# Splitting x in the first chunk of a counted graph sum: subtractions on VectorE, doubling on ScalarE, high parts in 16 bits

### Which function is being tuned?

```python
# N = 6250 nodes, E = 206250 edges sorted by dst (each node's self loop among them), 96 features
def mean_agg(x):
    return segment_sum(x[src], dst, N) * inv_deg
neigh1 = mean_agg(x); neigh2 = mean_agg(neigh1)
x = layernorm(x + 0.5 * neigh1 + 0.5 * neigh2)
# gated messages over the edges (x[src], edge_attr), summed by dst, then an update and two layernorms
x = layernorm(x + L1_gnn(x, src, dst, edge_attr))
```

### What does the change do?

GpSimd's two subtractions for each piece go to VectorE, `rest` of piece q behind the masks of group q of chunk 0 and `bottom` one group later. ScalarE makes all tops ahead of the chunk and each `mid` ahead of a group's evacuation in chunk 0. The doubling of x goes from GpSimd to ScalarE, one piece ahead of each evacuation of chunk 2. The rounded high part is written straight into the f16 tile; the copy to it is gone, and the `low` and `key` operations read f16.

```diff
 # gpsimd
-            rest_of_x(0)
-            for c in range(NC):
-                if c + 1 < NC:
-                    rest_of_x(c + 1)
-                bottom_of_x(c)
-            pool.wait_ge(split1.bottom, NC)
-            for c in range(NC):
-                nc.gpsimd.tensor_tensor(x_of(c), x_of(c), x_of(c), ALU.add).then_inc(s_twice, 1)
 # scalar
-            top_of_x(0)
             for c in range(NC):
-                if c + 1 < NC:
-                    top_of_x(c + 1)
-                mid_of_x(c)
+                top_of_x(c)
+            def twice_x(c):
+                nc.scalar.activation(x_of(c), x_of(c), ACT.Copy, scale=2.0).then_inc(s_twice, 1)
 # scalar, keep_counts
                 for q in range(CP):
+                    if is_first(c) and q < NC:
+                        mid_of_x(q)
+                    if isinstance(c, int) and c == 2 and q < NC:
+                        if q == 0:
+                            act.wait_ge(split1.bottom, NC)
+                        twice_x(q)
 # vector, before chunk 0
-            step(nc.vector.tensor_scalar(high_f, scaled, WHOLE, -WHOLE, ALU.add, ALU.add))
-            nc.vector.tensor_copy(high[:, 0:NQ * QT], high_f)
-            nc.vector.scalar_tensor_tensor(out=low[:, 0:NQ * QT], in0=high_f, scalar=-float(P), in1=src_f[:, 0:NQ * QT],
+            step(nc.vector.tensor_scalar(high[:, 0:NQ * QT], scaled, WHOLE, -WHOLE, ALU.add, ALU.add))
+            nc.vector.scalar_tensor_tensor(out=low[:, 0:NQ * QT], in0=high[:, 0:NQ * QT], scalar=-float(P), in1=src_f[:, 0:NQ * QT],
 ...
-            step(nc.vector.tensor_tensor(key[:, counted_tiles], high_f[:, counted_tiles], dst_scaled[:, counted_tiles],
+            step(nc.vector.tensor_tensor(key[:, counted_tiles], high[:, counted_tiles], dst_scaled[:, counted_tiles],
 # vector
+            def rest_of_x(c):
+                dve.wait_ge(split1.top, c + 1)
+                if c >= 2:
+                    dve.wait_ge(split1.bottom, c - 1)
+                nc.vector.tensor_tensor(rests[c % 2][:, :, :], x_of(c), x3_of(c, 0), ALU.subtract).then_inc(split1.rest, 1)
+            def bottom_of_x(c):
+                dve.wait_ge(split1.mid, c + 1)
+                nc.vector.tensor_tensor(x3_of(c, 2), rests[c % 2][:, :, :], x3_of(c, 1), ALU.subtract)\
+                    .then_inc(split1.bottom, 1)
 # vector, count_chunk, behind the masks of group q
+                    if is_first(c):
+                        if q < NC:
+                            rest_of_x(q)
+                        if q >= 1:
+                            bottom_of_x(q - 1)
```

More of the change, by code:

```diff
@@ L1238, in _ @@
             scaled = dst_i.bitcast(F32)[:, 0:NQ * QT]
-            high_f = src_rows_wide[:, 0:NQ * QT]
             step(nc.vector.tensor_scalar(scaled, src_f[:, 0:NQ * QT], P / 2 + 0.5, 1.0 / P, ALU.add, ALU.mult))
-            step(nc.vector.tensor_scalar(high_f, scaled, WHOLE, -WHOLE, ALU.add, ALU.add))
-            nc.vector.tensor_copy(high[:, 0:NQ * QT], high_f)
-            nc.vector.scalar_tensor_tensor(out=low[:, 0:NQ * QT], in0=high_f, scalar=-float(P), in1=src_f[:, 0:NQ * QT],
+            step(nc.vector.tensor_scalar(high[:, 0:NQ * QT], scaled, WHOLE, -WHOLE, ALU.add, ALU.add))
+            nc.vector.scalar_tensor_tensor(out=low[:, 0:NQ * QT], in0=high[:, 0:NQ * QT], scalar=-float(P), in1=src_f[:, 0:NQ * QT],
                                            op0=ALU.mult, op1=ALU.add)
             counted_tiles = slice(GTILES, NQ * QT)
-            step(nc.vector.tensor_tensor(key[:, counted_tiles], high_f[:, counted_tiles], dst_scaled[:, counted_tiles],
+            step(nc.vector.tensor_tensor(key[:, counted_tiles], high[:, counted_tiles], dst_scaled[:, counted_tiles],
                                          ALU.add))
```

### What does the profiler show before the change?

One profiled execution on the slowest core, in us unless ns is written; L12 is line 12 of the kernel. 1 busy time (PEld: TensorE's weight loads), 2 busy tenths in 40 slices (PEclk: granted clock), 3 DMA queues, 4 the chain that ended last, 5 costly groups with the idle time before them and its releaser, 6 DMA issues. The chain is left out here.

```text
span 3364.3 us, 53382 instructions
## 1 busy us (share of the span) xinstructions
PE 2497.6 (74%) x15525; PEld 2118.3 (63%) x15526; DVE 2074.7 (62%) x4655; ACT 837.4 (25%) x1135; POOL 2270.4 (67%) x2262
## 2 busy tenths in 40 slices
PE   4999999998999956666666666666666666666665
PEld 3777777777777746666565665656656566665653
DVE  9999999985333365555555555555555555555557
ACT  4555555541000021121211212121121211212111
POOL 5666566405777527777777777777777777777755
PEclk7999999999999977777777767777677777777777
DMA  6544444417878623333333333333333333333321
GB/s 154 173 159 167 167 170 159 154 59 257 282 268 279 210 73 92 91 94 91 93 92 92 93 91 93 92 92 92 92 93 91 93 92 91 93 92 93 91 70 29
DMA packets 206842, 416.29 MB, mean 124 GB/s; under 512 B 76543, under 2 KB 158016, under 8 KB 193482
## 3 DMA queue, kind: packets, MB, share of 16 engines
q0 software_dynamic: 105024, 201.96, 23.3%
q1 hardware_dynamic: 101770, 213.75, 18.1%
HBM read 317.44 MB, written 98.09 MB: 124 GB/s over the span
## 5 line engine op out<-in xcount | busy, mean ns | idle before, releaser
L660 POOL DMA_INDIRECT room<-hidden_table,idx x1612 | 1525.8, 947 | 505.3 <-issue 490.8
L963 PE MATMUL psum<-w_edge_sb,ea_sb 128*128 128x192 f32 x3232 | 1000.5, 496 | 525.6 <-DVE room L1677 524.2
L963 PEld LDWEIGHTS psum<-w_edge_sb,ea_sb 128*128 128x128 f32 x3232 | 923.3, 308 | 554.3 <-DVE room L1677 538.3
L1677 DVE TENSOR_TENSOR room<-room,psum 128x768 f32<-128x768 f32 x404 | 367.5, 951 | 662.8 <-DMA room<-hidden_table,idx 652.1
L760 PE MATMUL psum<-x,room 128*128 128x291 bf16 (+1 forms) x5488 | 763.7, 288 | 6.0 <-DVE x L1467 6.0
L620 POOL DMA_INDIRECT room<-x_table,row_index x480 | 537.1, 1119 | 288.4 <-issue 157.1
L1102 ACT ACTIVATE room<-room 128x768 f32<-128x768 f32 x404 | 340.6, 843 | 1402.1 <-DVE room L1677 1397.9
L760 PEld LDWEIGHTS psum<-x,room 128*128 128x128 f16 x5488 | 533.7, 97 | 163.4 <-DVE x L1467 7.3
L944 PEld LDWEIGHTS psum<-room 128*97 128x97 f32 x3224 | 296.2, 168 | 265.5 <-issue 206.1
L944 PE MATMUL psum<-room 128*97 128x64 f32 x3224 | 319.4, 253 | 193.5 <-DVE room L1698 193.5
L1064 ACT CAST room<-psum 128x784 f16<-128x784 f32 x448 | 361.8, 812 | 338.3 <-PE psum L753 337.8
(11 more groups left out here) (206 smaller groups left out, 1156.1 us busy)
## 6 DMA issues: line engine op xcount, KB each, us to landing
counts<-room SPq DMA_DIRECT2D x52, 1568.0 KB, 5.2
room<-counts SPq DMA_DIRECT2D x52, 1568.0 KB
ea_sb<-in_ea SPq DMA_DIRECT2D x202, 128.0 KB, 2.3
room<-hidden_table,idx POOLq DMA_INDIRECT x1612
room<-x_table,row_index POOLq DMA_INDIRECT x480
hidden_table<-room SPq DMA_DIRECT2D x7, 672.0 KB, 3.5
x_table<-x SPq DMA_DIRECT2D x1, 3601.5 KB, 23.5
x_table<-x SPq DMA_DIRECT2D x7, 514.5 KB, 5.3
```

The source lines that it names most:

```text
L660: pool.indirect_dma_start(hid[:, k, t, 0:D2], None, hidden_table, bass.IndirectOffsetOnAxis(ap=idx[:, k, t:t + 1].bitcast(U32), axis=0),). ...
L963: mm = nc.tensor.matmul(pre_ps[h][:, t, :], ea_sb[:, k, h * P:h * P + P], w_edge_sb[:, t, :], start=True, stop=True)
L1677: nc.vector.tensor_tensor(part, part, pre_ps[h], ALU.add).then_inc(pre_added, 1)
```

### How long did it take before?

| what | value |
|---|---|
| median time | 3368.4 us |
| profiled execution, time and span | 3366.09 us, 3364.3 us |
| busy over the span: PE, DVE, ACT, POOL | 74%, 62%, 25%, 67% |
| 29.1 to 45.0 us, of 15.9: PE, DVE, POOL busy; TensorE clock | 4.08, 15.82, 15.33; 0.50 |
| 45.0 to 62.0 us, of 17.0: PE, DVE, POOL busy; TensorE clock | 6.07, 16.72, 9.94; 0.50 |
| 62.0 to 80.0 us, of 18.0: PE, DVE busy; TensorE clock | 15.32, 17.10; 0.87 |
| 80.0 to 120.0 us, of 40.0: PE, DVE busy; TensorE clock | 40.00, 38.90; 1.00 |
| VectorE's key copies and `find_places` in chunk 0 | 52.50 to 58.37 us |
| store of the table of x issued; first and eighth gather start | 45.25; 69.60, 79.07 us |
| TensorE's period for one group in chunks 1 to 3, ScalarE's evacuation in it | 1.47 us, 0.81 us |
| ScalarE's cast of one piece of x (128x672) | 0.75 us |

### Did it help?

Run time went up by 0.98%.

The kernel with the change takes 3401.86 us (median of four, 3401.41 to 3402.94) against 3368.06 us before (median of four). The ratio is 1.0098, 95% interval 1.0086 to 1.0111: 33.8 us slower, where 9 us faster was forecast. The profiled execution has a span of 3400.1 us against 3364.3 us.

A forecast was written before the change was run, and what follows sets the result against it. VectorE was taken to set the pace through chunk 0, TensorE to be always busy from 80 us. Chunk 1 some 10 us sooner, less 1 us for TensorE's clock, gave 9 us less: 3359.2 us, range 3354.5 to 3364.0.

The forecast's parts named there:

- VectorE is slow in chunk 0 because GpSimd works beside it: Up to chunk 0's end: six `okey` masks take 7.35 us beside GpSimd, 1.58 us once GpSimd is silent.
- The strongest way to the other side: Chunk 0: VectorE's slowness mostly not GpSimd's doing; 12.0 us added, about 2 taken away, about 3378 us; no separate chance.
- The first mask of chunk 0 moves to 24.8 us, and chunk 1 starts at 51.3: VectorE ahead of chunk 1: first mask from 30.24 to about 24.8 us, chunk 0 26.5 us long, chunk 1 some 10 sooner.
- The 14 subtractions: New on VectorE in chunk 0: 0.86 us each by the second split's same operation, 12.0 us together.
- TensorE enters chunk 1 at half clock, 1 us lost: Start of chunk 1: TensorE, fed thinly by chunk 0, may enter at half clock, put at 1 us lost.
- ScalarE's doubling fits into chunk 2: Chunk 2: doubling adds about 0.75 us to a 0.81 us evacuation in a 1.47 us period; at most a few tenths.
- The gathered rows come just in time: the eighth gather at about 84 us, needed at about 90: Ahead of the loop: x's table stored about 5 us later, first used 10 us sooner; gathered rows should just fit.
- Whatever chunk 1 starts earlier is passed on to the end, not more: From 80 us on TensorE is always busy, so chunk 1's earlier start, some 10 us, carries through to the end.
- The 9 us less: Whole kernel: net gain forecast from chunk 1 starting some 10 us sooner and 1 us lost to TensorE's clock.

### Why was the prediction wrong?

The main cause is the place of VectorE's loop in its own code. The change puts 18 instructions more in front of the loop over the counted chunks (274 instead of 256), and from that place each of the 11 jumps back costs a wait of 2.8 to 3.1 us before the first mask. The wait is for instructions and not for data: the profile shows nothing that releases it, and over these turns an instruction queue moved 56 packets instead of 2. VectorE and TensorE are both near their limit in this loop (47.3 and 48.1 us busy in a turn of 49.7), so a turn grows from 49.8 to 53.4 us: 39 us in all, against a gain ahead of the loop. Some 30 of the 39 us are the waits: the four turns at full clock are 2.7 us longer than before in the mean. The rest is TensorE's clock. Seven turns had a mean clock of 0.97 instead of 1.00 and took another 1.4 us each.

Eighteen idle memsets added to the old kernel, and nothing else, made it 40.3 us slower (3404.73 against 3364.41 us). The complete change with the 26 increments that give semaphores their start values moved from VectorE to GpSimd, so that the loop starts at 248, took 3353.62 us, 10.8 us faster than the old kernel measured beside it; with 80 idle memsets instead, so that it starts at 354, it took 3355.22 us, 9.2 us faster. In the two kernels that have the wait the instruction queue moved 80 packets over the whole execution, in the four others 25.

By the Trainium skill, page "Runtime: NRT & Kernel Launch", section "Instruction fetch mechanics", an engine like this one holds 512 instructions in two blocks of 256, and a taken branch to a page that is not held has to fetch it first. An estimate from these figures: a loop of 321 instructions has room when it lies over two blocks and not when it touches three. The four places that were run fit such a rule: no wait at 248 and 256, a wait at 274, none again at 354. No run here shows how long a block is or where it begins, so it is argued, not shown, that this rule is the reason. That the place decides is shown. The same section calls the cost of running on over a block's edge mostly hidden and such a branch a stall; the trace agrees on the branch, with a stall of 2.99 us at the first jump.

Point by point:

- *VectorE is slow in chunk 0 because GpSimd works beside it.* Right. Six masks took 7.35 us beside GpSimd's subtractions in the old kernel; with GpSimd silent in chunk 0, three took 0.83 us. The strongest way to the other side that the prediction named, masks that stay slow, did not happen. The Trainium skill, page "Advanced Engine Details and Errata", section "GPSIMD Details", says that the two engines share a read and a write interface, with conflicts for VectorE's instructions in a 2-port mode or with two SBUF inputs. The trace agrees in so far as the masks slow down; it does not show their mode.
- *The first mask of chunk 0 moves to 24.8 us, and chunk 1 starts at 51.3.* Right within 1.2 us: 25.14 and 50.12 us. The 14 subtractions took 0.85 us each, where 0.86 was put.
- *TensorE enters chunk 1 at half clock, 1 us lost.* About right. The first seven products with x took 1.91 us instead of 1.05, at a mean granted clock of 0.65 from 45 to 62 us, and it was 1.00 from 62 to 80 us.
- *ScalarE's doubling fits into chunk 2.* Right: 0.77 to 0.81 us a piece, and TensorE kept its period of 1.47 us.
- *The gathered rows come just in time: the eighth gather at about 84 us, needed at about 90.* Wrong in the changed kernel's trace: TensorE waited 4.92 us, to 94.09 us. The eighth gather started at 87.91 us. From the first gather to the eighth 12.6 us passed instead of 9.5, and that is 3.1 of the 3.9 us by which it was late. But the late start alone does not make the wait: with the 80 idle memsets the eighth gather started at 87.31 us, and TensorE used the rows at 90.94 us without waiting for them. In the changed kernel the rows were there only 6.2 us after the eighth gather's start. Why they landed so late stays open, as does whether the wait occurs in every execution.
- *Whatever chunk 1 starts earlier is passed on to the end, not more.* This is the step that failed. It took the loop's turn for fixed because its operations were unchanged and TensorE had no slack (busy for 40.0 of 40 us from 80 us on, 193.7 of 200 from 200 us on). The turn grew by 3.55 us, eleven times. With the increments on GpSimd, and so the loop in a good place, the step holds: 12.0 us sooner at chunk 1, 9.0 to 12.7 us at every later milestone, 10.8 us in the median.

The 9 us less were thus about right for the work and wrong for the program: 39 us were added where no line of the diff acts. Of the 35.8 us between the two spans, 32.6 are there when the edge pass begins. The last 3 us lie in the edge pass, which took 2129.5 us in the old kernel, 2132.7 in the changed one, 2128.5 in the old one with 18 memsets, 2127.4 with the increments on GpSimd and 2126.6 with 80 memsets; no cause is claimed for it.

### What carries over to other kernels?

When a change adds or takes away instructions ahead of a long hardware loop, compare the loop's turn and the waits of its first operation in the two traces before judging the work that was moved. A wait "issue" once in each turn, together with more packets in an instruction queue, is a matter of where the code lies; some idle instructions more, or setup moved to another engine, tells it apart in one run and may mend it. Here that was the difference between 1.0% slower and 0.3% faster for the same work.

### What did the runs show of the hardware?

- A jump back in VectorE's program cost 2.8 to 3.1 us in one place of the loop and no such wait in three others, with the same 321 instructions in the loop. In the slow place an instruction queue moved 0.44 MB more over the 11 turns, 40 KB for each.
- VectorE's wait of 3 us is not absorbed by its lead of six masks. TensorE, which needs a new mask about every 0.5 us (1.47 us for three), waited 1.50 us behind the first jump and 0.77 us soon after, and this turn was 3.0 us longer than before (52.65 against 49.67 us).
- A thinly fed TensorE can lose its clock as well. In seven of 11 turns the granted clock was 0.97 in the mean and the turn took 1.4 us more than in the four at 1.00. Behind the third jump seven products with x took 1.91 us at 0.50 (1.2 of 2.4 GHz) instead of 1.05.
